# Half of the put DMAs behind the blocks, alternating lookups, and a new order of small steps on ScalarE and VectorE

## The chip, the cores and the metric

One core of a Trainium2 chip runs the whole program. The metric is the time on the device in microseconds (us). TensorE (PE) does the matrix products, ScalarE (ACT), VectorE (DVE) and GpSimd (POOL) the rest; SyncE (SP) issues most of the plain DMAs, GpSimd all the indirect ones. Each engine works through its own instructions in order, and they meet at semaphores.

## The reference

`x` is 100000 x 256 in float32. There are 125000 edges, sorted by destination: 100000 self loops and 25000 others. Two layers of a graph network, a residual and a layer norm:

```
def _sage_conv(x, src, dst, Wl, bl, Wr, num_nodes):
    agg = segment_sum(x[src], dst);  cnt = segment_sum(1, dst)
    mean = agg / maximum(cnt, 1)
    out = mean @ Wl.T + bl + x @ Wr.T
    return out / maximum(norm(out, axis=-1), 1e-12)
h = relu(_sage_conv(x, ...W1...));  h = _sage_conv(h, ...W2...)
result = layernorm(x + h)
```

## The kernel before

A node whose only edge is its self loop needs no gather: its mean is its own row, so both layers are one product with the sum of the two weights. The kernel computes all 100000 nodes in this dense way, and the nodes that have other edges a second time, from lists of their edges, in "blocks" of 8 columns of 128 edges (CB = 8, HB = 4 is half of them; here nb = 25 blocks).

`dense_and_first` runs the dense work of both layers and the first layer of the blocks. The dense work goes in 65 iterations (TRI) of 6 steps (PAIRS), each step two tiles of 128 rows. In step u TensorE multiplies layer 1 of step u + 1 into `ps_z1`, then layer 2 of step u - 1 into `ps_z2`, then transposes the h rows of step u into `ps_hT`. ScalarE's `step` copies hT, makes the relu of h (it waits for `z1_normed`), does `deviation` (a root for the layer norm), seeds the next `ps_z1` with the bias, and takes the squares and roots of both norms. VectorE's `step` does `residual`, `normalise`, and `norm_1`, the inverse norm of the next h rows.

The iterations come in stages: 5 early ones, 14 in which the edges are listed (`passes`), 3 between, 26 beside the 25 blocks (`with_columns`), 16 plain dense ones, and the last with the tail. Beside the blocks each step k also has a share of a block, by the tables SUM (VectorE sums gathered rows of a column), TURN (means, and transposes of them), MULTIPLY (copies `colT`, products, squares of their norm) and FINISH (VectorE's `inverse_norms` make `col_rn`, ScalarE's `finish` writes `col_out` and frees `ps_col`); a table's k above 5 is the next iteration's. A product of a pair waits for its copied colT and for the finish of the pair before, since both share a bank. GpSimd's order within a block is: the 8 gathers of the next block's records, then for each column q from 7 to 0 a gather of x rows (`gathered`), one of own rows (`own`), and a put, which writes the number of the node's slot into `redirect`, at the node. It waits ahead of each column for TensorE's transposes of that column in the block before. `rows` on VectorE makes the indices of half a block (src_i, dst_i, slot_i, put_i).

Behind the last block GpSimd fills some rows with zeros, puts the entry of a crossing run, waits for all puts, and then looks up, block after block, where each edge's source lies: a cast of 8 columns of indices out of `kept` (r_idx), 8 indirect DMAs from `redirect` (r_got), a wait until they have landed, a copy to `hrow`. All engines then meet, semaphores are cleared, and `second_layer` begins: it gathers h rows by `hrow`, so it needs all lookups and all stores of h.

Of the kernel before, what the change touches and what calls it, by code (L numbers as in the profile page):

```python
# [61 lines left out]
def build_gnn(nc, x, xT, xT_tail, src, dst, w1l, b1, w1r, w2l, b2, w2r, out):  # L62
# [22 lines left out]
    with ctx:  # L85
# [14 lines left out]
        nb_i = sb("nb_i", [1, 8], I32)  # L100
# [65 lines left out]
def alone_wait(eng, sem, value, mark):  # L166


    eng.wait_ge(sem, value)
    eng.sem_inc(mark)  # L170
# [181 lines left out]
def dense_and_first(nc, stack, v, b):  # L352
# [24 lines left out]
    r_idx, r_got = sb("r_idx", [P, CB], I32), sb("r_got", [P, CB], I32)  # L377
# [9 lines left out]
    z1_seeded, bias1_in = sem("z1_seeded"), sem("bias1_in")  # L387
    z2_free, bias2_in = sem("z2_free"), sem("bias2_in")
# [5 lines left out]
    r_put, indices = sems("r_put", 2), sems("indices", 2)  # L394
# [5 lines left out]
    f_has, f_run, f_goes_on, l_has, l_dst = (edges[n] for n in ("f_has", "f_run", "f_goes_on", "l_has", "l_dst"))  # L400
    f_bases, base_of, f_sum = (edges[n] for n in ("f_bases", "base_of", "f_sum"))
# [22 lines left out]
    a_made, ends_made, ends_got, bases_step = map(sem, ("a_made", "ends_made", "ends_got", "bases_step"))  # L424
    scattered = sems("scattered_pass", PASSES)
    coming, coming_dst = sb("coming", [P, KEPT, CB]), sb("coming_dst", [P, CB])
    r_asked, r_found, r_kept = sem("r_asked"), sem("r_found"), sem("r_kept")
# [106 lines left out]
    with nc.Block() as block:  # L534
# [93 lines left out]
        def _(pool):  # L628
# [30 lines left out]
            listings = all_passes(pool)  # L659
            alone_wait(pool, listing_moved, 16, v["mark"])  # L660
# [11 lines left out]
            alone_wait(pool, ends_made, 1, v["mark"])  # L672
# [4 lines left out]
            def gather_records(i):  # L677
                alone_wait(pool, e_made, i + 1, v["mark"])
                for q in range(CB):
                    nc.gpsimd.indirect_dma_start(got[:, q, :], None, v["recs"],  # L680
                                                 bass.IndirectOffsetOnAxis(v["e_idx"][:, q:q + 1], 0)).then_inc(rec_got, 16)

            gather_records(0)
            with pool.Fori(0, nb) as i:
                pool.wait_ge(conv_step, 5 * i + 4)
                gather_records(i + 1)
                for q in reversed(range(CB)):

                    if q % HB == HB - 1:
                        alone_wait(pool, indices[q < HB], i + 1, v["mark"])  # L690
# [6 lines left out]
                    nc.gpsimd.indirect_dma_start(v["redirect"], bass.IndirectOffsetOnAxis(v["put_i"][:, q:q + 1], 0),  # L697
                                                 v["slot_i"][:, q:q + 1], None,
                                                 bounds_check=N - 1, oob_is_err=False).then_inc(r_put[q < HB], 16)
# [22 lines left out]
            pool.wait_ge(kept_made, nb + 1)  # L722
            for half in range(2):
                alone_wait(pool, r_put[half], 16 * HB * nb, v["mark"])
            with pool.Fori(0, nb) as i:
                nc.gpsimd.tensor_copy(r_idx[:], kept[:, bass.ds(i, 1), 0, :].rearrange("p o c -> p (o c)")).then_inc(r_asked, 1)
                alone_wait(pool, r_asked, i + 1, v["mark"])
                for q in range(CB):
                    nc.gpsimd.indirect_dma_start(r_got[:, q:q + 1], None, v["redirect"],  # L729
                                                 bass.IndirectOffsetOnAxis(r_idx[:, q:q + 1], 0)).then_inc(r_found, 16)  # L730
                pool.wait_ge(r_found, 16 * CB * i + 16 * CB)
                nc.gpsimd.tensor_copy(v["hrow"][:, bass.ds(i, 1), :].rearrange("p o c -> p (o c)"), r_got[:]).then_inc(r_kept, 1)
                pool.wait_ge(r_kept, i + 1)
# [88 lines left out]
        def _(act):  # L822
# [12 lines left out]
            act.dma_start(bias1[:], bass.AP(v["b1"].tensor, 0, [[0, P], [0, 2], [1, D]])).then_inc(bias1_in, 16)  # L835
            act.dma_start(bias2[:], bass.AP(v["b2"].tensor, 0, [[0, P], [0, 2], [1, D]])).then_inc(bias2_in, 16)
# [55 lines left out]
            def step(i, k, now=None, before=None, early=False, total=None, seeded=2):  # L892
                u = PAIRS * i + k
                delayed(act, i, k, 1, early, lambda: copy_hT(u))
                act.wait_ge(z1_normed, u + 1)
# [23 lines left out]
                if isinstance(u, int) and u == 0:  # L919
                    act.wait_ge(bias1_in, 16)  # L920
# [35 lines left out]
        def _(dve):  # L956
# [28 lines left out]
            def prepare(n):  # L985
# [20 lines left out]
                if n == 9:  # L1006
                    dve.wait_ge(bias2_in, 16)
                    dve.wait_ge(numbered, 1)
                    then(ve.tensor_tensor(v["key"][:], listed[:], pos1[:, 0:EPR], ALU.mult))
# [38 lines left out]
                if n == 20:  # L1048
# [5 lines left out]
                    then(ve.tensor_scalar(v["nb_i"][:, 3:4], v["nb_i"][:, 0:1], -1.0, None, ALU.add))  # L1054
                    ve.tensor_scalar(v["nb_i"][:, 2:3], nbi[:], float(FEWB), None, ALU.add).then_inc(nb_known, 1)
# [30 lines left out]
            def end_keys():  # L1086

                at = nc.s_assert_within(CB * nb_e[0] + 2 * CB - 1, 0, WIDE + 2 * CB - 1,
                                        skip_runtime_bounds_check_because="nb is at most MAXB")
                ve.tensor_copy(ends[:, 0:1], v["order"][:, bass.ds(at, 1)])  # L1090
                then(ve.tensor_copy(ends[:, 1:2], v["order"][:, 2 * CB:2 * CB + 1]))
                ve.tensor_scalar(ends_idx[:], ends[:], -1.0, 0.0, ALU.add, ALU.max).then_inc(ends_made, 1)
# [58 lines left out]
            def rows(i, half):  # L1151
# [3 lines left out]
                dve.wait_ge(r_put[half], 16 * HB * i)  # L1155
# [3 lines left out]
                ve.tensor_copy(v["dst_i"][:, part], coming_dst[:, part])  # L1159
                ve.tensor_scalar(v["slot_i"][:, part], v["slot_i"][:, part], float(P * CB), None, ALU.add)  # L1160
                ve.tensor_copy(v["put_i"][:, part], coming[:, 1, part]).then_inc(indices[half], 1)
# [54 lines left out]
            def step(i, k, now=None, before=None, early=False, total=None, seeded=2):  # L1216
# [447 lines left out]
```

## Time and profile before

| | |
|---|---|
| median of 3 runs | 2726.96 us (2726.0 to 2729.79) |
| the profiled execution, its time | 2729.53 us |
| its span, first to last instruction | 2727.9 us |
| busy over the span | PE 93%, weight loads 78%, DVE 87%, ACT 83%, POOL 60% |
| first block's cur copy to the last's | 588.3 to 1705.0 us |
| lookups, first cast to last hrow copy | 1719.35 to 2123.33 us |
| first VectorE instruction of layer 2 | 2162.46 us |

Times are from one profiled execution. An instruction's time overlaps that of the next one on its engine by a part, so the distance from start to start is what it costs in a full queue. "Idle before" is the time in which the engine stood ahead of an instruction, and the name behind the arrow is what ended it. A DMA that GpSimd issues shows the time of the issue, not that of the transfer.

### The profile page before, as it was taken

What the parts mean: (1) busy time and instruction counts of PE and PEld (TensorE: products, weight loads), DVE (VectorE), ACT (ScalarE), POOL (GpSimd) and SP (SyncE); (2) the same over time, 40 slices, a digit from 0 to 9 for tenths busy, and PEclk for the clock granted to TensorE, in tenths of its full rate; (3) what the DMA queues carried; (4) which work ended last, traced back from release to release, by engine and by line L of the source; (5) the groups of instructions that cost most, each with busy time, mean ns of one, the idle gap of its engine ahead of it and who ended that gap; (6) DMA issues with size and microseconds to landing.
All of it is one profiled execution on the core that took longest, in us unless ns stands there. A gap on an engine that the chain in (4) does not pass through costs nothing. (4 is left out here: it accounts for less than half of the span.)

```text
span 2727.9 us, 62981 instructions
## 1 busy us (share of the span) xinstructions
PE 2546.7 (93%) x13172; PEld 2124.6 (78%) x13172; DVE 2372.0 (87%) x9130; ACT 2274.7 (83%) x8180; POOL 1640.4 (60%) x1718
## 2 busy tenths in 40 slices
PE   7999999999999999999999999999999698888886
PEld 6777777777888888888888888888888577777775
DVE  6989999998888888888888888899999799899896
ACT  6888888888888888888888888999999577777775
POOL 1035555547777777777777774454445267777775
PEclk9999999999999999999999999999999899999998
DMA  6677767677777777777777777777777566666663
GB/s 213 233 247 236 231 234 238 227 264 243 247 244 232 242 251 232 237 249 231 246 242 242 237 244 241 247 264 267 268 261 265 192 184 190 190 187 191 190 188 111
DMA packets 297254, 625.82 MB, mean 229 GB/s; under 512 B 65402, under 2 KB 170105, under 8 KB 297190
## 3 DMA queue, kind: packets, MB, share of 16 engines
q1 hardware_dynamic: 200832, 492.73, 53.2%
q0 software_dynamic: 65760, 104.47, 14.0%
q10 hardware_dynamic: 30598, 27.94, 3.1%
q8 instruction: 20, 0.33, 0.1%
q14 instruction: 44, 0.36, 0.0%
HBM read 340.08 MB, written 288.51 MB: 230 GB/s over the span
## 5 line engine op out<-in xcount | busy, mean ns | idle before, releaser
L760 PE MATMUL ps_z2b<-w2s_sb,hT 128*128 128x256 f32 x1560 | 376.3, 384 | 6.2 <-ACT hT L890 2.8
L760 PE MATMUL ps_z1a<-w1s_sb,xT_tile 128*128 128x256 f32 x1568 | 375.0, 382 | 3.4 <-DMA xT_tile<-xT 3.0
L665 POOL DMA_INDIRECT listing<-a_val,a_idx x224 | 218.1, 974 | 266.1 <-DVE a_idx L1262 204.5
L760 PE MATMUL ps_z2a<-w2s_sb,hT 128*128 128x256 f32 x1568 | 373.9, 381 | 4.1 <-ACT hT L890 2.5
L760 PE MATMUL ps_z1b<-w1s_sb,xT_tile 128*128 128x256 f32 x1560 | 372.0, 382 | 4.2 <-issue 3.5
L760 PEld LDWEIGHTS ps_z2b<-w2s_sb,hT 128*128 128x128 f32 x1560 | 289.0, 190 | 68.6 <-ACT hT L890 28.2
L760 PEld LDWEIGHTS ps_z2a<-w2s_sb,hT 128*128 128x128 f32 x1568 | 293.9, 190 | 58.6 <-ACT hT L890 17.0
L1207 DVE TENSOR_SCALAR o_tile<-o_tile,mv,rstd 128x256 f32<-128x256 f32 x782 | 303.3, 429 | 14.4
L760 PEld LDWEIGHTS ps_z1a<-w1s_sb,xT_tile 128*128 128x128 f32 x1568 | 283.6, 191 | 37.8 <-DMA xT_tile<-xT 3.7
L760 PEld LDWEIGHTS ps_z1b<-w1s_sb,xT_tile 128*128 128x128 f32 x1560 | 283.0, 191 | 36.5 <-issue 4.0
L1188 DVE BATCH_NORM_STATS2 stats<-o_tile 128x6 f32<-128x256 f32 x782 | 294.5, 419 | 13.4
L693 POOL DMA_INDIRECT gathered<-x,src_i x200 | 195.4, 977 | 119.1 <-PE ps_colT L284 62.6
L1418 POOL DMA_INDIRECT gathered<-h_all,get_idx x200 | 201.3, 1007 | 102.7 <-issue 44.2
L1424 POOL DMA_INDIRECT out<-col_out,put_idx x200 | 211.9, 1060 | 76.5 <-issue 58.2
L890 ACT COPY hT<-ps_hT 128x512 f32<-128x512 f32 x391 | 223.7, 572 | 23.4 <-issue 14.1
L697 POOL DMA_INDIRECT redirect<-slot_i,put_i x200 | 205.7, 1029 | 61.2 <-issue 60.9
L680 POOL DMA_INDIRECT got<-edge_records,e_idx x208 | 197.4, 949 | 73.1 <-issue 59.3
L729 POOL DMA_INDIRECT r_got<-redirect,r_idx x200 | 190.9, 954 | 79.9 <-issue 61.3
L797 PE MATMUL ps_hT<-ident,h_tile 128*128 128x128 f32 x1564 | 235.0, 273 | 1.6 <-ACT h_tile L899 1.3
L282 PE MATMUL ps_colT<-ident,mean 128*128 128x128 f32 x804 | 162.6, 284 | 77.3 <-ACT mean L274 76.0
L695 POOL DMA_INDIRECT own<-x,dst_i x200 | 191.5, 957 | 62.3 <-issue 47.7
L797 PEld LDWEIGHTS ps_hT<-ident,h_tile 128*128 128x128 f32 x1564 | 191.9, 141 | 32.6 <-ACT h_tile L899 4.1
(216 smaller groups left out, 6768.5 us busy)
## 6 DMA issues: line engine op xcount, KB each, us to landing
xT_tile<-xT SPq DMA_DIRECT2D x195, 512.0 KB, 5.1
x_tile<-x SPq DMA_DIRECT2D x195, 512.0 KB
h_all<-h_tile SPq DMA_DIRECT2D x195, 512.0 KB
out<-o_tile SPq DMA_DIRECT2D x195, 512.0 KB
self_x<-own ACTq DMA_DIRECT2D x201, 128.0 KB
h_all<-col_out SPq DMA_DIRECT2D x201, 128.0 KB
own<-h_all SPq DMA_DIRECT2D x201, 128.0 KB
x_own<-self_x SPq DMA_DIRECT2D x201, 128.0 KB
```

What stands on the lines that cost most here:

```text
L665: nc.gpsimd.indirect_dma_start(listed_at, bass.IndirectOffsetOnAxis(a_idx[n][:, q:q + 1], 0), a_val[n][:, q:q + 1], None, bounds_check=P * ...
L680: nc.gpsimd.indirect_dma_start(got[:, q, :], None, v["recs"], bass.IndirectOffsetOnAxis(v["e_idx"][:, q:q + 1], 0)).then_inc(rec_got, 16)
L693: nc.gpsimd.indirect_dma_start(b["gathered"][:, q, 0:D], None, x, bass.IndirectOffsetOnAxis(v["src_i"][:, q:q + 1], 0)).then_inc(s["gather ...
L695: nc.gpsimd.indirect_dma_start(b["own"][:, q, 0:D], None, x, bass.IndirectOffsetOnAxis(v["dst_i"][:, q:q + 1], 0)).then_inc(s["own"][q], 16)
L697: nc.gpsimd.indirect_dma_start(v["redirect"], bass.IndirectOffsetOnAxis(v["put_i"][:, q:q + 1], 0), v["slot_i"][:, q:q + 1], None, bounds_ ...
L760: last = te.matmul(z[:, r, :], aT[:, r, h, :], w[:, h, :], start=False, stop=(r == 1 and h == H - 1), skip_group_check=seeded)
L797: last = te.transpose(ps_hT[:, r, h * P:(h + 1) * P], ht[k // 2][:, 2 * (k % 2) + r, h * P:(h + 1) * P], ident[:])
L890: se.copy(hT[:].rearrange("p r h c -> p (r h c)"), ps_hT[:].rearrange("p r c -> p (r c)")).then_inc(hT_copied, 1)
L1188: last = ve.bn_stats(stats[:, r, :], ot[t][:, j + r, :])
L1207: last = ve.tensor_scalar(ot[t][:, j + r, :], ot[t][:, j + r, :], mv[:, par, r, 0:1], rstd[:, r:r + 1], ALU.subtract, ALU.mult)
L1418: nc.gpsimd.indirect_dma_start(b["gathered"][:, q, 0:D], None, table, bass.IndirectOffsetOnAxis(get_idx[j // HB][:, q % HB:q % HB + 1], 0) ...
L1424: nc.gpsimd.indirect_dma_start(out, bass.IndirectOffsetOnAxis(put_idx[j // HB][:, q % HB:q % HB + 1], 0), b["col_out"][:, q, :], None, bou ...
```

## The change

Four things change.

- The puts of columns 7 to 4 (q of HB and above) leave the block loop. Behind the blocks `put_late` issues them for two blocks in turn, each with its own buffers for indices and slot numbers, which a cast and an add on GpSimd fill; the add counts on by two blocks; two adds ahead of them make the first values. VectorE makes slot_i and put_i only for columns 3 to 0.
- The lookups go by two sets of buffers: `get` of a block is issued ahead of the wait and copy (`keep`) of the block before. Both new runs go over an even number of blocks, 2 x pairs; pairs is made in `nb_i[8]`.
- ScalarE's `step` does `finish` and `deviation` ahead of the relu, where it did them behind it.
- VectorE's `step` does a step's first column sum ahead of `norm_1`; a second sum stays behind it.

Besides, a few semaphores are merged (the two biases' into one, `ends_made` into `e_made`).

```diff
@@ GpSimd, in the block loop
-                    nc.gpsimd.indirect_dma_start(v["redirect"], ...put_i[:, q:q + 1]...,
-                                                 v["slot_i"][:, q:q + 1], ...).then_inc(r_put[q < HB], 16)
+                    if q < HB:
+                        nc.gpsimd.indirect_dma_start(v["redirect"], ...put_i[:, q:q + 1]...,
+                                                     v["slot_i"][:, q:q + 1], ...).then_inc(r_put, 16)
@@ GpSimd, behind the blocks
-            pool.wait_ge(kept_made, nb + 1)
-            for half in range(2):
-                alone_wait(pool, r_put[half], 16 * HB * nb, v["mark"])
-            with pool.Fori(0, nb) as i:
-                nc.gpsimd.tensor_copy(r_idx[:], kept[:, bass.ds(i, 1), 0, :]...).then_inc(r_asked, 1)
-                alone_wait(pool, r_asked, i + 1, v["mark"])
-                for q in range(CB):
-                    nc.gpsimd.indirect_dma_start(r_got[:, q:q + 1], None, v["redirect"], ...).then_inc(r_found, 16)
-                pool.wait_ge(r_found, 16 * CB * i + 16 * CB)
-                nc.gpsimd.tensor_copy(v["hrow"][:, bass.ds(i, 1), :]..., r_got[:]).then_inc(r_kept, 1)
-                pool.wait_ge(r_kept, i + 1)
+            alone_wait(pool, kept_made, nb + 1, v["mark"])
+            def put_late(i, par, round):
+                if not isinstance(i, int):
+                    alone_wait(pool, late_put_out[par], 16 * HB * round, v["mark"])
+                nc.gpsimd.tensor_copy(late_put[par][:], kept[:, block_of(i), 1, HB:CB]...)
+                nc.gpsimd.tensor_scalar(late_slot[par][:], late_slot[par][:], float(2 * P * CB), None,
+                                        ALU.add).then_inc(late_made, 1)
+                alone_wait(pool, late_made, 3 + i, v["mark"])
+                for q in range(HB):
+                    nc.gpsimd.indirect_dma_start(v["redirect"], ...late_put[par][:, q:q + 1]...,
+                                                 late_slot[par][:, q:q + 1], ...).then_inc(late_put_out[par], 16)
+            def get(i, par, moves):
+                nc.gpsimd.tensor_copy(r_idx[par][:], kept[:, block_of(i), 0, :]...).then_inc(r_moved, 1)
+                alone_wait(pool, r_moved, moves, v["mark"])
+                for q in range(CB):
+                    nc.gpsimd.indirect_dma_start(r_got[par][:, q:q + 1], None, v["redirect"], ...).then_inc(r_found[par], 16)
+            def keep(i, par, round, moves):
+                alone_wait(pool, r_found[par], 16 * CB * round + 16 * CB, v["mark"])
+                nc.gpsimd.tensor_copy(v["hrow"][:, block_of(i), :]..., r_got[par][:]).then_inc(r_moved, 1)
+                alone_wait(pool, r_moved, moves, v["mark"])
...
+            for par in range(2):
+                alone_wait(pool, late_put_out[par], 16 * HB * pairs, v["mark"])
+            alone_wait(pool, r_put, 16 * HB * nb, v["mark"])
+            get(0, 0, 1)
+            get(1, 1, 2)
+            keep(0, 0, 0, 3)
+            with pool.If(pairs > 1):
+                with pool.Fori(1, pairs) as i:
+                    get(2 * i, 0, 4 * i)
+                    keep(2 * i - 1, 1, i - 1, 4 * i + 1)
+                    get(2 * i + 1, 1, 4 * i + 2)
+                    keep(2 * i, 0, i, 4 * i + 3)
+            keep(2 * pairs - 1, 1, pairs - 1, 4 * pairs)
@@ ScalarE, step
                 delayed(act, i, k, 1, early, lambda: copy_hT(u))
+                for block, j in beside(FINISH, k, now, before):
+                    finish(block, j)
+                delayed(act, i, k, 3, early, lambda: deviation(i, k, (k + 1) % 2))
                 act.wait_ge(z1_normed, u + 1)
...
                 last.then_inc(h_made, 1)
-                for block, j in beside(FINISH, k, now, before):
-                    finish(block, j)
-                delayed(act, i, k, 3, early, lambda: deviation(i, k, (k + 1) % 2))
@@ VectorE, rows
-                dve.wait_ge(r_put[half], 16 * HB * i)
+                if half:
+                    dve.wait_ge(r_put, 16 * HB * i)
...
@@ VectorE, step
                 delayed(dve, i, k, 3, early, lambda: normalise(i, k, (k + 1) % 2))
+                sums = [(block, j) for block, columns in beside(SUM, k, now, None) for j in columns]
+                for block, j in sums[:1]:
+                    col["column_sum"](dve, block, j)
                 if not is_tail(i):
                     norm_1(u + 1)
+                for block, j in sums[1:]:
+                    col["column_sum"](dve, block, j)
-                for block, columns in beside(SUM, k, now, None):
-                    for j in columns:
-                        col["column_sum"](dve, block, j)
@@ VectorE, prepare: pairs - 1 into nb_i[8]
+                    then(ve.tensor_scalar(nbi2[:], v["nb_i"][:, 0:1], 1.0, None, ALU.add))
+                    then(ve.tensor_scalar(nbi2[:], nbi2[:], 1, None, ALU.logical_shift_right))
+                    then(ve.tensor_scalar(v["nb_i"][:, 8:9], nbi2[:], -1.0, None, ALU.add))
```

## Rows read from the trace of the kernel before

**Rows 1.** Busy us of each engine in two stretches, and instructions; beside blocks, then dense.

```profile
1000.00:1340.00 340.00, 331.36 (x1743) 278.93 (x1742) 288.22 (x1140) 291.29 (x1041) 243.07 (x249) 1.00 0.74 240
...
1900.00:2120.00 220.00, 219.39 (x1109) 187.25 (x1108) 205.05 (x775) 212.55 (x831) 106.86 (x133) 1.00 0.79 266
```

**Rows 2.** Timeline of VectorE, cur copies: start us, us; three blocks apart.

```profile
1048.80 0.19 DVE L1164 COPY cur<-coming 128x40 f32<-128x40 f32 x1
...
1179.98 0.19 DVE L1164 COPY cur<-coming 128x40 f32<-128x40 f32 x1
```

**Rows 3.** Groups of GpSimd over the span: busy us, mean ns, then idle before.

```profile
L697 POOL DMA_INDIRECT redirect<-slot_i,put_i x200 | 205.7, 1029 | 61.2 <-issue 60.9 <-PE ps_colT L284 0.3
...
L693 POOL DMA_INDIRECT gathered<-x,src_i x200 | 195.4, 977 | 119.1 <-PE ps_colT L284 62.6 <-issue 55.9 <-DVE coming L1146 0.3
```

**Rows 4.** Waits beside the blocks, 640 to 1705: us in total, times, longest.

```profile
PE ps_col L300 <- ACT colT L291: 22.0, 24, 1.1
...
DVE q L204 <- ACT rt L885: 38.4, 74, 0.8
```

**Rows 5.** Timeline of ScalarE in step k = 2 of one block.

```profile
1282.42 0.59 ACT L890 COPY hT<-ps_hT 128x512 f32<-128x512 f32 x1 [0.23 <-PE ps_hT L797]
...
1283.48 0.84 ACT L899 ACTIVATE h_tile<-ps_z1a,rn 128x256 f32<-128x256 f32 x2 [0.48 <-DVE rn L207]
...
1285.12 0.84 ACT L874 ACTIVATE col_out<-ps_col,col_rn 128x256 f32<-128x256 f32 x2 [0.80 <-DVE col_rn L207]
...
1285.85 0.29 ACT L859 ACTIVATE rt<-mv,ln_eps 128x2 f32<-128x2 f32 x1
...
1286.04 1.07 ACT L291 COPY colT<-ps_colT 128x512 f32<-128x512 f32 x2
```

**Rows 6.** Timeline of VectorE in the same block, steps k = 0 and 1.

```profile
1273.94 0.17 DVE L204 RECIPROCAL q<-rt 128x2 f32<-128x2 f32 x1 [0.56 <-ACT rt L885]
...
1279.28 0.34 DVE L1160 TENSOR_SCALAR slot_i<-slot_i 128x4 int32<-128x4 int32 x1
...
1279.42 0.21 DVE L204 RECIPROCAL q<-rt 128x2 f32<-128x2 f32 x1
...
1283.35 0.48 DVE L224 SCALAR_TENSOR_TENSOR acc<-acc,cur,gathered 128x257 f32<-128x257 f32 x1
...
1284.73 0.15 DVE L204 RECIPROCAL col_q<-col_rt 128x2 f32<-128x2 f32 x1
```

**Rows 7.** Timeline of GpSimd where the lookups begin.

```profile
1713.52 1.01 POOL L719 DMA_INDIRECT redirect<-f_num,f_put  x1 [2.78 <-issue]
...
1719.35 0.18 POOL L726 CAST r_idx<-kept 128x8 int32 x1 [4.82 <-DMA redirect<-f_num,f_put]
...
1735.81 0.97 POOL L729 DMA_INDIRECT r_got<-redirect,r_idx  x1 [0.79 <-POOL r_idx L726]
```

**Rows 8.** Timeline at the junction: GpSimd, SyncE's queue, VectorE.

```profile
2123.33 0.19 POOL L732 COPY hrow<-r_got 128x8 int32 x1 [5.36 <-DMA r_got<-redirect,r_idx]
...
2156.82 0.59 SPq L444 DMA_DIRECT2D h_all<-col_out  x1
...
2162.46 0.27 DVE L1548 MEMSET acc<- 128x257 f32 x1 [6.46 <-PEq L333]
```

**Rows 9.** Timeline of ScalarE and TensorE in the dense stretch.

```profile
1899.48 0.84 ACT L899 ACTIVATE h_tile<-ps_z1b,rn 128x256 f32<-128x256 f32 x2
...
1901.50 0.60 PE L797 MATMUL ps_hT<-ident,h_tile 128*128 128x128 f32 x4
```

**Rows 10.** Groups of GpSimd's lookups over the span; the first row is min/median/max ns.

```profile
L729 POOL DMA_INDIRECT r_got<-redirect,r_idx x200: 940/944/1103, 1720.3 to 2117.0; - x100
...
L729 POOL DMA_INDIRECT r_got<-redirect,r_idx x200 | 190.9, 954 | 79.9 <-issue 61.3 <-POOL r_idx L726 18.5
...
L726 POOL CAST r_idx<-kept 128x8 int32 x25 | 4.9, 195 | 14.5 <-POOL hrow L732 9.7 <-DMA redirect<-f_num,f_put 4.8
...
L732 POOL COPY hrow<-r_got 128x8 int32 x25 | 4.7, 188 | 114.1 <-DMA r_got<-redirect,r_idx 114.1
```

More of the change, by code:

```diff
@@ L376, in dense_and_first @@
     stats, mv, rstd = sb("stats", [P, 2, 6]), sb("mv", [P, 2, 2, 2]), sb("rstd", [P, 2])
-    r_idx, r_got = sb("r_idx", [P, CB], I32), sb("r_got", [P, CB], I32)
+    r_idx, r_got = ([sb(f"{n}{par}", [P, CB], I32) for par in range(2)] for n in ("r_idx", "r_got"))
+    late_put, late_slot = ([sb(f"{n}{par}", [P, HB], I32) for par in range(2)] for n in ("late_put", "late_slot"))
     ps_hT, ps_z1 = pb("ps_hT"), [pb("ps_z1a"), pb("ps_z1b")]
@@ L659, in _ @@
             listings = all_passes(pool)
+            pairs = pool.value_load(v["nb_i"][0:1, 8:9], min_val=0, max_val=(MAXB + 1) // 2 - 1) + 1
             alone_wait(pool, listing_moved, 16, v["mark"])
@@ L671, in _ @@
             alone_wait(pool, record_out, 16 * PARTS, v["mark"])
-            alone_wait(pool, ends_made, 1, v["mark"])
+            alone_wait(pool, e_made, 1, v["mark"])
             for n in range(2):
@@ L677, in gather_records @@
             def gather_records(i):
-                alone_wait(pool, e_made, i + 1, v["mark"])
+                alone_wait(pool, e_made, i + 2, v["mark"])
                 for q in range(CB):
@@ L696, in _ @@
                                                  bass.IndirectOffsetOnAxis(v["dst_i"][:, q:q + 1], 0)).then_inc(s["own"][q], 16)
-                    nc.gpsimd.indirect_dma_start(v["redirect"], bass.IndirectOffsetOnAxis(v["put_i"][:, q:q + 1], 0),
-                                                 v["slot_i"][:, q:q + 1], None,
-                                                 bounds_check=N - 1, oob_is_err=False).then_inc(r_put[q < HB], 16)
+                    if q < HB:
+                        nc.gpsimd.indirect_dma_start(v["redirect"], bass.IndirectOffsetOnAxis(v["put_i"][:, q:q + 1], 0),
+                                                     v["slot_i"][:, q:q + 1], None,
+                                                     bounds_check=N - 1, oob_is_err=False).then_inc(r_put, 16)
             q = CB - 1
@@ new lines, in _ @@
+            for par in range(2):
+                nc.gpsimd.tensor_scalar(late_slot[par][:], v["slot0"][:, HB:CB], float(P * CB * (par - 2)), None,
+                                        ALU.add).then_inc(late_made, 1)
+            pool.wait_ge(late_made, 2)
+            for par in range(2):
+                put_late(par, par, 0)
+            with pool.If(pairs > 1):
+                with pool.Fori(1, pairs) as i:
+                    for par in range(2):
+                        put_late(2 * i + par, par, i)
@@ new lines, in _ @@
+            for par in range(2):
+                alone_wait(pool, late_put_out[par], 16 * HB * pairs, v["mark"])
[3 more added lines that the diff above has]
+            keep(0, 0, 0, 3)
+            with pool.If(pairs > 1):
+                with pool.Fori(1, pairs) as i:
+                    get(2 * i, 0, 4 * i)
+                    keep(2 * i - 1, 1, i - 1, 4 * i + 1)
+                    get(2 * i + 1, 1, 4 * i + 2)
+                    keep(2 * i, 0, i, 4 * i + 3)
@@ L1006, in prepare @@
                 if n == 9:
-                    dve.wait_ge(bias2_in, 16)
+                    dve.wait_ge(biases_in, 32)
                     dve.wait_ge(numbered, 1)
@@ L1091, in end_keys @@
                 then(ve.tensor_copy(ends[:, 1:2], v["order"][:, 2 * CB:2 * CB + 1]))
-                ve.tensor_scalar(ends_idx[:], ends[:], -1.0, 0.0, ALU.add, ALU.max).then_inc(ends_made, 1)
+                ve.tensor_scalar(ends_idx[:], ends[:], -1.0, 0.0, ALU.add, ALU.max).then_inc(e_made, 1)
             def end_records():
@@ L1158, in rows @@
                 ve.tensor_copy(v["src_i"][:, part], coming[:, 0, part])
-                ve.tensor_copy(v["dst_i"][:, part], coming_dst[:, part])
-                ve.tensor_scalar(v["slot_i"][:, part], v["slot_i"][:, part], float(P * CB), None, ALU.add)
-                ve.tensor_copy(v["put_i"][:, part], coming[:, 1, part]).then_inc(indices[half], 1)
+                if half == 0:
+                    ve.tensor_copy(v["dst_i"][:, part], coming_dst[:, part]).then_inc(indices[half], 1)
+                else:
+                    ve.tensor_copy(v["dst_i"][:, part], coming_dst[:, part])
+                    ve.tensor_scalar(v["slot_i"][:, part], v["slot_i"][:, part], float(P * CB), None, ALU.add)
+                    ve.tensor_copy(v["put_i"][:, part], coming[:, 1, part]).then_inc(indices[half], 1)
             def next_block(i):
```

34 lines of the change are left out of this document (21 added, 13 removed).

## The prediction

> **What bounds the kernel now.** I read the busy time by stretch first. In the stretch with blocks beside the dense rows TensorE is busy 331.4 of 340 us, in the dense stretch behind it 219.4 of 220 us [rows 1]. So TensorE sets the pace of layer 1, and all that it visibly idles beside the blocks is 8.64 us in 340. The reader should also see GpSimd fall from 243 of 340 us to 107 of 220 us: behind the blocks it does only the lookups, and they leave it idle half the time.
>
> The copies into cur give the period of a block: three in 131.18 us, 43.73 us each [rows 2]. TensorE's idle share of that is 43.73 x 8.64 / 340 = 1.11 us, or 28 us over the 25 blocks. That is the most that an order of work on ScalarE and VectorE can visibly give back.
>
> The busy groups of GpSimd beside the blocks say how near it is to being the pace-maker [rows 3]. A put takes 1.03 us and follows 0.30 us of idle: 1.33 us, eight of them a block. But GpSimd waited 62.6 us in all for the transposes of TensorE ahead of the gathers, 2.5 us a block. It is paced by TensorE and has room left.
>
> Then the waits of TensorE and VectorE beside the blocks [rows 4]: TensorE stood 22.0 us (24 times 0.92) for a copied colT, once in each block; VectorE stood 38.4 us (74 times 0.52) for the root of the next h rows' norm, three times a block. The timelines of ScalarE and VectorE [rows 5, 6] show why the first happens: in step k = 2 the relu starts at 1283.48 after 0.48 us of waiting, the pair's finish at 1285.12 after 0.80 us more, and the copies of colT at 1286.04, late.
>
> Last the junction of the two layers. GpSimd's lookups run from 1719.35 [rows 7] to the last hrow copy at 2123.33, while SyncE issues its last store of layer 1 at 2156.82 and VectorE's first memset of layer 2 comes at 2162.46 [rows 8]. So the lookups, which the second layer needs, are hidden today with roughly 37 us to spare. This margin is what the change must be held against.
>
> **The change, part by part.**
>
> *Half of the puts leave the block.* Four DMA issues of 1.33 us go, 5.3 us of GpSimd's work a block. What covers them today is TensorE's pace: GpSimd already waits 2.5 us a block there, and will now wait about 7.8 us. Worth 0. With them go VectorE's slot_i and put_i for that half: the slot_i instruction starts at 1279.28 and the next step's first one at 1279.42, so 0.14 us a block, and it goes from just the stretch in which VectorE is late (below).
>
> *Finish and deviation ahead of the relu, first column sum ahead of the norm.* In step 2 the finish cannot start until col_rn is there, and VectorE makes col_rn behind both the norm of the next rows and the column sum, whichever comes first. The finish thus starts no earlier by itself, and the relu, 0.73 us from start to start (as the finish pair, of the same shape, from 1285.12 to 1285.85) [rows 5], now stands between it and the copies of colT instead of ahead of both: 0.73 us lost. Against it: the column sum (1283.35 to 1284.73, 1.38 us) goes ahead of a norm for which VectorE stood 0.56 us at 1273.94 in step 0 [rows 6]. Put first, it fills that wait, and VectorE comes 0.56 us earlier into the long run of instructions at the end of which col_rn stands. With the 0.14 us above: 0.73 - 0.56 - 0.14 = +0.03 us a block, about +1 us over 25. Bounds: all of the seen idle returned, -28 us; none of VectorE's gain arriving, +0.73 x 25 = +18 us. I take +1.
>
> In the steps without columns only the deviation moves. It takes 0.19 us from start to start (1285.85 to 1286.04) [rows 5], by which the relu comes later. The relu at 1899.48 runs 0.84 us, to 1900.32, and TensorE wants it at 1901.50 [rows 9]: cover of 1.2 us against 0.19. Worth 0. If that cover were gone, 0.19 us a step over some 235 such steps would be 45 us; TensorE's 0.6 us of idle in 220 says it isn't.
>
> *What is put behind the blocks.* nb is 25 (200 puts by eight), so pairs is 13 and both new runs go over 26 blocks. Everything here is serial on GpSimd, and nothing of GpSimd's runs beside it.
>
> A late put block: a cast (0.19), an add (no such row; bounded by 0, overlapping the cast, and by a copy's 0.19; I take 0.19 as it is the same kind of small instruction), 0.79 us until the first DMA as ahead of a block's first lookup at 1735.81 [rows 7], four puts of 1.03 with three gaps of 0.30, and 0.40 us to the next cast as behind the hrow copy (9.7 us in 24) [rows 10]. 0.19 + 0.19 + 0.79 + 4.12 + 0.90 + 0.40 = 6.59 us, times 26 = 171.3 us. Its wait for the puts of two blocks before is covered by 6.6 us of the other block's issue, against 5.83 us from an issue to its landing (1713.52 to 1719.35) [rows 7].
>
> A lookup block: a cast 0.19, 0.79, eight issues of 0.954 with seven gaps of 0.30 [rows 10], then 0.40 + 0.19 + 0.40 around the hrow copy: 11.70 us, times 26 = 304.2 us. What goes is the wait for the landing, 114.1 us in 25 blocks [rows 10], 4.56 us each; what comes is a 26th block. Before, 25 blocks took 404 us.
>
> Walk: first cast at 1719.35, plus about 0.65 for the two adds on late_slot and their wait, 1720.0; puts to 1891.3; the last landing, 5.83 us behind an issue that starts 1.43 us before that, at 1895.7; lookups 304.2 us more, 2199.9; the last lookups' landing, of whose 4.56 us the copy of the block before hides 1.0, 3.6 us. GpSimd ends at 2203.5.
>
> By the Trainium skill (DMA: Bandwidth & Descriptors, Rules for kernel authors) a DMA is issued early and its semaphore waited on late, so that its fixed cost overlaps; its section on the anatomy of one DMA gives about 2.0 us for that cost. The sum by that figure as an estimate: 25 x 2.0 = 50 us saved by alternating. The trace's 114.1 us is larger, and the sum above goes by it.
>
> Today the layer's last store is issued at 2156.82, and 5.6 us later VectorE starts layer 2. I take 3.6 us of these for the landing (an estimate; it lies between 0 and 5.6), so 2.0 us go by between the last engine's end and layer 2. Then VectorE starts at 2205.5 in place of 2162.46: **+43 us**. TensorE idles through it, and nothing behind it changes. What makes pairs is three small VectorE instructions, under 1 us, once; the joined wait for the two biases is met once, in the first step, and takes the place of two that the trace shows no stop at.
>
> Sum: +43 at the junction, +1 beside the blocks: +44. The profiled execution has a span of 2727.9 and a time of 2729.5, so 2773.5; it lies 2.6 us above the median of the runs, 2726.96, so 2771 by that. I say **2774 us**.
>
> Its own range: the put block lies between 6.3 us (the add hidden, and no idle to the next cast but 0.30) and 7.2 us (one more wait of 0.40 and some for the loop), -8 to +16; the gap ahead of the hrow copy between 0 and 0.8 us, -10 to +10. Together 2756 to 2800.
>
> **The rivals.**
>
> 1. *The tail stays hidden* (not slower). It decides at the price per block on GpSimd. From 1720.0 to the landing of the last store at about 2160.4, less 8.0 us of landings, 432 us are there for 26 blocks: 16.6 us each. I need 6.59 + 11.70 = 18.29. For it speaks that the bare issues, 4 x 1.33 + 8 x 1.25 = 15.4 us, would fit; against it that the 0.79 and 0.40 us around each small copy recur in every block of the trace. Then only the block stage is left, +1: 2730, or down to 2702 if the whole seen idle came back. Chance 0.07: 0.04 no change, 0.03 faster.
>
> 2. *The relu is truly late.* VectorE's 0.56 us does not reach step 2, because another wait catches it. Then +18 us beside the blocks and the tail behind it: 2792. For it speaks that ScalarE then has no work left to fill its wait for col_rn, in any of the four steps with a finish; against it that VectorE's rows from 1279.28 to 1284.73 show no idle time that could swallow the gain [rows 6]. Chance 0.12.
>
> 3. *GpSimd's issues stretch beside VectorE.* If all 312 issues of the tail cost the 1.103 us of the longest lookup, not 0.954 [rows 10], that is 0.15 x 312 = +47 us: 2821. Against it: the median of 200 is 0.944, beside a VectorE that is busy 93% of the time. Chance 0.05. The Trainium skill (SBUF — State Buffer, A bandwidth-pool intuition that's wrong) has such a mechanism: a VectorE instruction in a two-port mode locks GpSimd out of writing descriptors, and a DMA of 0.62 us took about 3.1 us. The trace's longest, 1.103 us, disagrees with that size here.
>
> **How the numbers follow.** The forecast has 0.76; the rivals 0.07, 0.12 and 0.05. Eight in ten: from the forecast's low end, 2756, past rival 2 to 2806; this leaves out rivals 1 and 3 and the edges. Slower by over 0.2% (5.5 us, about what a measurement of this kernel can tell from no change): 0.76 + 0.12 + 0.05 = 0.93; within 0.2%: 0.04; faster: 0.03.
>
> **What would show it.** Right: the last hrow copy near 2205, behind the last store; 104 late puts in some 172 us; hrow copies 11.7 us apart on average; a long wait of VectorE and TensorE at the junction, on GpSimd; cur copies still 43.7 us apart; TensorE's wait for colT in step 2 still about 0.9 us. Wrong: hrow copies under 10 us apart, or a block period that moves by over 0.5 us; then the term for the tail or for the relu fails.

## The result, and the profile after

The changed kernel took 2756.99 us, median of four runs (2754.34 to 2765.84), the kernel before on the same chip 2728.08 us: ratio 1.0112, 95% interval 1.0088 to 1.0136. The profiled execution is the longest of the four, 2765.84 us with a span of 2764.2. Run again beside other kernels, the change gave 2758.49 us (2757.82 to 2763.47), ratio 1.0116 (1.0101 to 1.0132), its profiled execution a span of 2757.5. It is slower by 29 to 31 us; 44 to 47 us were forecast.

The two stretches of [rows 1] and a third at the junction of the layers, in the same columns:

```profile
1000.00:1340.00 340.00, 333.30 (x1749) 280.19 (x1747) 284.25 (x1129) 290.60 (x1042) 212.84 (x221) 1.00 0.74 241
1900.00:2120.00 220.00, 218.84 (x1093) 182.49 (x1092) 205.16 (x763) 213.12 (x818) 152.51 (x191) 1.00 0.76 261
2164.00:2200.00 36.00, 0.00 (x0) 0.00 (x0) 1.04 (x4) 0.00 (x0) 16.24 (x21) 0.50 0.09 28
```

Beside the blocks TensorE is busier by 1.9 us in 340 and GpSimd has shed 30 us. In the dense stretch GpSimd is busy 152.5 us instead of 106.9, and TensorE does 16 matmuls fewer. At the junction TensorE does nothing for 36 us, at a granted clock of 0.50, the 1.2 GHz level, while GpSimd alone works.

GpSimd's timeline, against [rows 7] and [rows 8]: the first late put block, the turn to the lookups, and the last lookup block.

```profile
1719.59 0.55 POOL L759 TENSOR_SCALAR late_slot<-slot 128x4 int32<-128x4 int32 x2 [8.38 <-issue]
1720.21 0.19 POOL L735 CAST late_put<-kept 128x4 int32<-128x4 f32 x1
1720.46 0.22 POOL L736 TENSOR_SCALAR late_slot<-late_slot 128x4 int32<-128x4 int32 x1
1721.58 1.20 POOL L740 DMA_INDIRECT redirect<-late_slot,late_put  x1 [0.90 <-POOL late_slot L736]
...
1725.64 0.97 POOL L740 DMA_INDIRECT redirect<-late_slot,late_put  x1 [0.30 <-issue]
1726.59 0.22 POOL L735 CAST late_put<-kept 128x4 int32<-128x4 f32 x1
...
1882.56 0.98 POOL L740 DMA_INDIRECT redirect<-late_slot,late_put  x1 [0.30 <-issue]
1887.49 0.19 POOL L746 CAST r_idx<-kept 128x8 int32<-128x8 f32 x1 [3.95 <-DMA redirect<-late_slot,late_put]
...
2174.80 0.21 POOL L755 COPY hrow<-r_got 128x8 int32 x1
2175.26 0.19 POOL L746 CAST r_idx<-kept 128x8 int32 x1 [0.26 <-POOL hrow L755]
...
2185.95 0.20 POOL L755 COPY hrow<-r_got 128x8 int32 x1
2188.42 0.19 POOL L755 COPY hrow<-r_got 128x8 int32 x1 [2.26 <-DMA r_got<-redirect,r_idx]
2201.86 0.97 POOL L1474 DMA_INDIRECT gathered<-h_all,get_idx  x1 [13.24 <-DVE get_idx L1647]
```

The first late cast is at 1720.21 (forecast 1720.0). Put blocks are mostly 6.24 us apart (casts at 1726.59, 1732.85, 1739.09), 6.28 us on average. Lookup blocks are 11.51 us apart on average; no copy but the last waits for a landing. The last hrow copy lies at 2188.42, where the kernel before had it at 2123.33.

What the engines of the layer-1 block do at its end (us from the start at the row's end):

```profile
L537 SPq DRAIN  x1: 7/7/7, 2168.4 to 2168.4; - x1
L537 POOLq COMPARE_BRANCH  x1: 41/41/41, 2188.8 to 2188.8; - x1
L537 POOLq DRAIN  x1: 7917/7917/7917, 2189.0 to 2189.0; - x1
L537 SPq EVENT_SEMAPHORE  x1: 17/17/17, 2197.1 to 2197.1; - x1
```

SyncE reaches the end at 2168.4; GpSimd at 2189.0, and there it drains for 7.92 us before anyone is released. Then the semaphores are cleared, and VectorE starts layer 2:

```profile
2199.54 0.27 DVE L1604 MEMSET acc<- 128x257 f32 x1 [34.96 <-PEq L333]
```

In the kernel before, the same instruction is there, in cover: it starts at 2123.9, while SyncE comes to the block's end at 2159.8.

```profile
L534 POOLq DRAIN  x1: 7182/7182/7182, 2123.9 to 2123.9; - x1
...
L534 SPq DRAIN  x1: 7/7/7, 2159.8 to 2159.8; - x1
```

The waits between 640 and 1705, against [rows 4]:

```profile
DVE col_q L204 <- ACT col_rt L315: 119.6, 54, 2.8
POOL gathered L697 <- PE ps_colT L284: 116.9, 27, 5.3
...
PE ps_col L300 <- ACT colT L291: 16.2, 24, 0.9
```

TensorE's wait for colT fell from 22.0 to 16.2 us, and VectorE's for the h rows' root, 38.4 us before, is gone from the list. The block became shorter by about as much as TensorE waits less: 4.6 us over 24 blocks.

### The profile page after: what moved, and what is told of

Same layout as the page of the kernel before. It is cut to its first block and busy times, and to the rows that moved or that the text cites. A ratio compares the mean times of both kernels' runs of the same rounds, so it can differ in the third digit from the quotient of the medians.

```text
span 2764.2 us, 63200 instructions
## 1 busy us (share of the span) xinstructions
PE 2556.1 (92%) x13172; PEld 2122.0 (77%) x13172; DVE 2365.3 (86%) x9081; ACT 2294.6 (83%) x8180; POOL 1657.6 (60%) x1786
## 5 line engine op out<-in xcount | busy, mean ns | idle before, releaser
L1242 DVE BATCH_NORM_STATS2 stats<-o_tile 128x6 f32<-128x256 f32 x782 | 294.5, 419 | 13.4
L749 POOL DMA_INDIRECT r_got<-redirect,r_idx x208 | 197.8, 951 | 79.9 <-issue 59.5
L311 ACT ACTIVATE col_junk<-ps_col 128x256 bf16<-128x256 f32 x402 | 150.5, 380 | 100.6 <-PE ps_col L302 100.6
L274 ACT ACTIVATE mean<-sum,inv 128x256 f32<-128x256 f32 x402 | 183.3, 511 | 51.5 <-DVE inv L245 51.4
```

Source lines behind the costliest of these rows:

```text
L749: nc.gpsimd.indirect_dma_start(r_got[par][:, q:q + 1], None, v["redirect"], bass.IndirectOffsetOnAxis(r_idx[par][:, q:q + 1], 0)).then_inc ...
L1242: last = ve.bn_stats(stats[:, r, :], ot[t][:, j + r, :])
```

## The experiments

To compare kernels I cut each profiled execution at three instants: the second cur copy, the last one 24 blocks later, and layer 2's first gather. The parts are the start, the blocks, the dense rows with the junction, and layer 2; "SyncE" is when SyncE's queue comes to the end of layer 1.

```
kernel        start   24 blocks (one)  to layer 2  layer 2   span   SyncE
before        655.0  1050.0 (43.75)      459.8     563.1   2727.9  2159.8
changed       658.7  1045.4 (43.56)      497.8     562.3   2764.2  2168.4
after_again   657.4  1045.0 (43.54)      497.5     557.6   2757.5  2166.5
reorder_only  658.1  1057.3 (44.05)      468.7     563.2   2747.3  2179.1
act_only      654.3  1069.5 (44.56)      466.4     562.1   2752.4  2185.3
fin_ahead     653.2  1071.8 (44.66)      458.5     562.7   2746.2  2178.5
dve_only      653.7  1044.9 (43.54)      459.4     562.2   2720.2  2153.0
alt_only      654.8  1050.5 (43.77)      461.5     564.9   2731.7  2161.5
tail_only     656.5  1044.3 (43.51)      504.4     559.8   2765.0  2157.6
late_serial   656.0  1045.0 (43.54)      575.2     558.6   2834.8  2157.0
two_late_dve  658.8  1044.2 (43.51)      463.2     563.1   2729.3  2161.2
f_put_later   658.5  1044.8 (43.53)      496.5     559.1   2758.9  2166.3
no_drain      657.8  1045.4 (43.56)      496.9     561.9   2762.1  2166.8
no_drain_both 656.0  1045.3 (43.55)      490.2     563.2   2754.7  2164.8
```

The block column repeats to 0.03 us between kernels that share the blocks' code. The start spreads over 5.6 us and layer 2, in which nothing is changed, over 7.3 us, so a total of one execution says less than the parts.

**Both orders alone.** The kernel before, with ScalarE's and VectorE's new orders:

```
-    relu; finish; deviation
+    finish; deviation; relu
...
-    norm_1(u + 1); column_sum(all of the step)
+    column_sum(first of the step); norm_1(u + 1); column_sum(the others)
```

> The kernel before with the two new orders alone (ScalarE: finish and deviation ahead of the relu; VectorE: first column sum ahead of the norm); GpSimd as before. Theory of the tail: the lookups stay hidden, cur copies come 43.5 to 43.8 us apart (43.75 before, 43.56 in the whole change), the dense iterations keep their 24.1 us, and the time stays within 6 us of the kernel before. Rival, the relu is late everywhere: the dense stretch behind the blocks slows as it does in the whole change (TensorE gives 862 instead of 882 instructions in 175 us), about 9 us over that stretch, and the time rises by 8 us or more.

2743.24 us, ratio 1.0053 (1.0039 to 1.0066): 15 us slower. The rival was right. Half lies in the blocks (+0.30 us each), half behind them (+8.9 us). The step "+1 us" of the prediction does not hold for the orders alone; the next three kernels take them apart.

**ScalarE's order alone, VectorE's order alone, the finish alone.**

> The kernel before with ScalarE's new order alone: finish and deviation ahead of the relu; VectorE's order, puts and lookups as before. Theory (ScalarE's wait for its own relu, which the deviation used to fill, now stands open in each of its steps): the dense steps cost the 8.9 us that both orders together cost, the relu-late steps of the blocks 0.1 to 0.3 us a block, in all 2736 to 2745 us. Rival (VectorE's column sum ahead of the norm is what costs, as it makes the norm late): within 3 us of the kernel before.

> The kernel before with VectorE's new order alone: a step's first column sum ahead of the next norm. Theory (the sum fills the wait ahead of the norm): within 3 us of the kernel before, or up to 5 us faster; the wait of VectorE for the root falls from 38 us to under 10. Rival (the norm comes late in steps 1 to 5 of a block, by up to 0.56 us each): 5 to 15 us slower, dense rows unchanged.

The third keeps the deviation where it was:

```
-    relu; finish; deviation
+    finish; relu; deviation
```

> The kernel before with only the finish moved ahead of the relu; the deviation stays between the relu and the seed. Theory (exposed wait): the dense rows have no finish, so they run as before (steps of 3.84 to 3.9 us); in the blocks only the three steps with a finish change, by at most 0.1 us each: 2725 to 2733 us. Rival (the finish ahead of the relu makes the relu and with it TensorE late): 25 blocks by 0.3 us and more, 2736 us or above.

act_only 2756.03 us, ratio 1.0103 (1.0088 to 1.0119); dve_only 2721.83 us, ratio 0.9976 (0.9966 to 0.9986); fin_ahead 2747.73 us, ratio 1.0065 (1.0051 to 1.0079). act_only lies 11 us above what was expected: the dense part (+6.6 us to layer 2) is about as expected, the blocks cost 0.81 us each instead of 0.1 to 0.3. dve_only gained slightly more than the 5 us expected at most. For fin_ahead the rival was right: the finish ahead of the relu costs 0.9 us a block, 22 us over 24. It stalls ScalarE for col_rn (52.5 us in all, 18.1 before) with the relu behind it, and VectorE and TensorE get their wait in turn. The waits of fin_ahead between 640 and 1705:

```profile
DVE q L204 <- ACT rt L885: 52.9, 95, 0.8
ACT col_out L874 <- DVE col_rn L207: 52.5, 29, 2.6
...
PE ps_col L300 <- ACT colT L291: 40.1, 24, 2.1
```

TensorE's wait for colT went from 0.92 to 1.67 us a time, +0.75. In dve_only it is 17.4 us in all instead of 22.0, and that is most of what its blocks gain. VectorE's order takes 0.21 us a block off by itself and 0.51 us when the finish is ahead (44.56 to 44.05).

Behind the blocks it is the deviation that costs: act_only needs 466.4 us to layer 2, fin_ahead 458.5. ScalarE's dense steps in fin_ahead, with the deviation between the relu and the seed, which waits for that relu because it overwrites the tile that the relu reads:

```profile
1947.02 0.84 ACT L901 ACTIVATE h_tile<-ps_z1a,rn 128x256 f32<-128x256 f32 x2
1947.75 0.30 ACT L859 ACTIVATE rt<-mv,ln_eps 128x2 f32<-128x2 f32 x1
1947.93 0.60 ACT L922 COPY ps_z1a<-bias 128x512 f32<-128x512 f32 x1
...
1950.97 0.84 ACT L901 ACTIVATE h_tile<-ps_z1b,rn 128x256 f32<-128x256 f32 x2
```

and in act_only, with the deviation ahead of the relu:

```profile
1949.59 0.30 ACT L859 ACTIVATE rt<-mv,ln_eps 128x2 f32<-128x2 f32 x1
1949.79 0.83 ACT L902 ACTIVATE h_tile<-ps_z1a,rn 128x256 f32<-128x256 f32 x2
1950.65 0.59 ACT L922 COPY ps_z1a<-bias 128x512 f32<-128x512 f32 x1
...
1953.77 0.83 ACT L902 ACTIVATE h_tile<-ps_z1b,rn 128x256 f32<-128x256 f32 x2
```

From relu to seed it is 0.91 us with the deviation between and 0.86 us with nothing between: there the deviation costs 0.05 us, because it fills ScalarE's wait for its own relu. Ahead of the relu it costs 0.20 us. The step shown goes from 3.95 to 3.98 us. From 1900 to 2080 the mean of 44 steps goes from 3.94 to 4.03 us, and the shortest from 3.84 to 3.98. TensorE loses it a step further on: `copy_hT` comes later, and the weight loads of the layer-2 product wait for it. In the same 180 us, act_only and then fin_ahead:

```profile
PEld ps_z2b L760 <- ACT hT L890: 7.6, 23, 0.5
PEld ps_z2a L760 <- ACT hT L890: 4.9, 22, 0.2
```

```profile
PEld ps_z2b L760 <- ACT hT L890: 3.7, 13, 0.4
...
PEld ps_z2a L760 <- ACT hT L890: 0.2, 1, 0.2
```

Those waits are 12.5 us in act_only and 3.9 us in fin_ahead. The two busy rows of that stretch, in the same order:

```profile
1900.00:2080.00 180.00, 179.01 (x892) 149.20 (x891) 167.24 (x624) 174.25 (x668) 84.42 (x107) 1.00 0.78 262
```

```profile
1900.00:2080.00 180.00, 180.00 (x916) 154.45 (x915) 168.27 (x639) 174.89 (x687) 87.40 (x110) 1.00 0.76 266
```

TensorE is "busy" 179.0 of 180 us in the one and does 24 matmuls fewer: its busy share hardly shows the loss, its count does. A trace can lack some matmuls, but ScalarE's count says the same (668 against 687). Ahead of the blocks, where the deviation moved too, no such cost shows: the two starts are 654.3 and 653.2 us.

**The parts of the tail.** Alternating lookups alone, with all puts in their block:

```
+    get(2 * i, 0, 4 * i)
+    keep(2 * i - 1, 1, i - 1, 4 * i + 1)
+    get(2 * i + 1, 1, 4 * i + 2)
+    keep(2 * i, 0, i, 4 * i + 3)
```

> The kernel before with the alternating lookups alone (26 blocks), all puts inside the blocks, old orders. Theory of the tail: the lookups take 26 x 11.4 = 296 us and end near 2022 instead of 2123, all of it hidden, and the time is that of before within 5 us. Rival, denser indirect DMAs slow the dense rows beside them: the iterations between 1720 and 2020 get longer than 24.1 us, by up to 0.6 us each, and the time rises by up to 7 us.

Late puts with the lookups as they were, and late puts with alternating lookups, both with the old orders:

```
-            with pool.If(pairs > 1):
-                with pool.Fori(1, pairs) as i:
-                    get(2 * i, 0, 4 * i)
...
+            with pool.Fori(0, nb) as i:
+                get(i, 0, 2 * i + 1)
+                keep(i, 0, i, 2 * i + 2)
```

> The late puts alone, with lookups one block at a time as before, old orders. Theory of the tail with a drain: puts 1720 to 1887, lookups 25 x 16.16 = 404 us to 2291, then GpSimd's drain of 7 to 8 us and 2.6 us to layer 2, which starts near 2302 instead of 2162: 139 us more, about 2867 us. Theory without the drain as a cost of the tail: about 8 us less, 2859 us. Rival, the dense rows and not GpSimd end the layer: no more than 2766 us.

> The whole change without the two new orders. Theory of the tail: GpSimd's run behind the blocks is the same, 167 us of puts and 301 us of lookups, its start is set by the end of the blocks, and the time equals that of the whole change within 6 us. Rival, the new orders carry part of the loss: the time is nearer to the kernel before, by 8 us or more. Its dense iterations beside late puts and lookups tell whether GpSimd's DMAs (24.7 us an iteration as in the whole change) or the new order of ScalarE (24.1 us here) slow them.

alt_only 2732.14 us, ratio 1.0019 (1.0010 to 1.0029): its last hrow copy is at 2019.1, 104 us earlier than before, and nothing waits for it. It is still 4 us slower than before, 1.7 of them between the blocks and layer 2 and 1.8 in layer 2; why was not found. late_serial 2837.12 us, ratio 1.0396 (1.0380 to 1.0413); last hrow copy at 2263.1. tail_only 2767.29 us, ratio 1.0145 (1.0130 to 1.0161); last hrow copy at 2191.8. In both SyncE comes to layer 1's end at 2157 to 2158, earlier than before, so the whole loss is GpSimd's tail outlasting it. late_serial ends 22 to 30 us below what was expected: its copies of hrow waited 3.2 us each for the landing instead of the 4.56 us of before. Beside the dense rows (1905 to 2150) 16 of them waited 4.1 us each, behind the dense rows (from 2160) the last seven 1.6 us each.

```profile
L755 POOL COPY hrow<-r_got 128x8 int32 x25 | 4.7, 189 | 79.8 <-DMA r_got<-redirect,r_idx 79.8
```

tail_only misses its expectation, the whole change's time within 6 us: it is 9 to 10 us slower. Its way to layer 2 is 6.8 us longer than in the changed kernel: 4.0 us of that is GpSimd's idle time ahead of its first add (12.42 against 8.38 us), 2.5 us the lookups (303.4 against 300.9 us).

These two kernels also show what fewer puts, and the two VectorE instructions that go with them, do beside the blocks: -0.24 us a block in tail_only, -0.21 in late_serial, with the old orders. TensorE's wait for colT is 17.0 us in tail_only. VectorE's order alone and fewer puts alone thus reach the same 43.5 us, and no kernel here has a shorter block; whether that is a floor was not tested.

**The changed kernel again, and three edits to its tail.**

> The changed kernel, unaltered, to have it beside the others on one chip. Theory (the end is set by GpSimd's tail, and the orders cost nothing inside the whole change): ratio 1.011 to 1.014, 2757 to 2766 us; blocks 43.5 to 43.6 us apart, last row copy of the lookups 21 to 27 us behind the dense rows, about 8 us of drain behind it. Rival (the profiled execution of 2765.8 us is the true level, and the orders add to the tail): above 2766 us.

2758.49 us, as expected. Its blocks are 43.54 us long and SyncE ends 20 us ahead of the last hrow copy.

```
-            pool.wait_ge(f_put_out, 16)
             alone_wait(pool, kept_made, nb + 1, v["mark"])
...
             alone_wait(pool, r_put, 16 * HB * nb, v["mark"])
+            pool.wait_ge(f_put_out, 16)
             get(0, 0, 1)
```

> The changed kernel, in which GpSimd waits for the landing of its one put of the carried rows (issued just ahead of the late puts) behind the late puts instead of ahead of them. Theory (the 8.4 us of idle ahead of the first add are mostly this landing): about 5 to 6 us less, 2752 us; idle ahead of the first add 2.5 to 3.5 us. Rival (the idle is the engine's own start of new code, as it was 12.5 us in two other kernels with the same wait): no change, 2757 us.

2758.03 us, ratio 1.0110 (1.0092 to 1.0128). The idle time ahead of the first add is 7.6 us instead of 8.4: the landing, 2.1 us behind the issue in the changed kernel's trace, was not what it waited for. The indices in `kept` were not either: VectorE wrote the last of them at 1672.2. What it is stays open.

GpSimd's drain taken from layer 1's block, and then also from the small block that clears the semaphores:

```
-    with nc.Block() as block:
+    with nc.Block(no_gpsimd_drain=True) as block:
```

> The changed kernel, whose layer-1 block ends without GpSimd's drain (all of GpSimd's transfers are waited for by semaphore ahead of it); nothing else is changed. Theory (the drain of 7.9 us stands between the last row copy and layer 2, since GpSimd ends last): about 7.9 us less, 2750 us, and from the last row copy to the clearing of the semaphores under 1 us instead of 8.2. Rival (the drain waits for the landing of transfers that layer 2 or the next drain would wait for too): 2757 us, the 8 us come back at another place.

> The changed kernel with GpSimd's drain left out at the end of both the layer-1 block and the block that clears the semaphores; the one at the end of layer 2 stays. Theory (the drain of 7.9 us is what the first drain behind the lookups costs, wherever it stands, and layer 2's own end pays its 8.8 us in any case): the junction becomes about 8 us shorter, 2749 to 2751 us, the last drain stays at 8.8 us. Rival (layer 2's first gathers then wait for the same work of the queue, or the last drain grows by it): 2757 us or above.

no_drain 2762.74 us, ratio 1.0129 (1.0111 to 1.0146). All queues left layer 1 at 2187.5, and GpSimd then drained in the next block:

```profile
L333 POOLq DRAIN  x1: 7917/7917/7917, 2189.5 to 2189.5; - x1
```

The first drain behind the lookups pays, as the rival said. no_drain_both 2756.43 us, ratio 1.0109 (1.0092 to 1.0126). There the first gather follows the last hrow copy by 5.4 us instead of 13.4, and the drain at the very end of the kernel stays what it is (8.80 us before):

```profile
2186.09 0.19 POOL L755 COPY hrow<-r_got 128x8 int32 x1 [2.25 <-DMA r_got<-redirect,r_idx]
2191.49 0.97 POOL L1474 DMA_INDIRECT gathered<-h_all,get_idx  x1 [5.21 <-DVE get_idx L1647]
```

```profile
L1433 POOLq DRAIN  x1: 8815/8815/8815, 2745.7 to 2745.7; - x1
```

So the drain's place and price at the junction are shown, yet the median is only 2.1 us below after_again, not 8, and lies above the 2749 to 2751 us expected. The profiled execution has layer 2 at 563.2 us against 557.6. Six of the seven kernels with a hidden tail have 562 to 563 us there, the seventh 564.9; those with a late tail have 557.6 to 563.2, and the two executions of the changed kernel alone differ by 4.7 us there. Whether removing the drain gives its time back in layer 2 is open.

**Two late puts a block instead of four**, alternating lookups, VectorE's new order, ScalarE's old one:

```
 HB = CB // 2
+LQ = 6
+LN = CB - LQ
...
-                    if q < HB:
+                    if q < LQ:
```

> The kernel before with two puts a block of the eight behind the blocks instead of four, alternating lookups, and VectorE's new order; ScalarE's order stays as before. Theory (the change loses at the tail only because it is longer than the dense rows): put blocks of 3.7 us, 26 of them 96 us, then 301 us of lookups, ending near 2118 us, 35 us ahead of the last store and hidden with the drain; blocks as with VectorE's order alone or up to 0.12 us shorter: 2718 to 2723 us. Rival (late puts slow the dense rows, or the new start of the tail costs by itself): above 2726 us.

2730.79 us, ratio 1.0012 (1.0002 to 1.0023). That is above the expected 2718 to 2723 us, where the rival put it. The junction's loss is gone, as the theory says: GpSimd's last hrow copy is at 2135.8, its drain ends by 2144.3, SyncE's queue ends at 2161.2.

```profile
L539 POOLq DRAIN  x1: 7912/7912/7912, 2136.4 to 2136.4; - x1
...
L539 SPq DRAIN  x1: 7/7/7, 2161.2 to 2161.2; - x1
```

But it is 9 us slower than dve_only, 5.1 us of it in the start and 3.8 us in the dense stretch, and its blocks are no shorter (43.51 against 43.54). Why start and dense stretch are longer was not found. Put blocks cost 4.25 us (110.5 us for 26) instead of the 3.7 expected: with two puts in each, 12 of the casts stood 13.7 us in all for the puts of two blocks earlier. **The best version is dve_only: VectorE's first column sum ahead of the next norm and nothing else, 6 us faster than before (ratio 0.9976).**

## Why the prediction was right in direction and high in size

*The tail outlasts the dense rows: right.* The last hrow copy lies 20 us behind SyncE's end, VectorE and TensorE wait for GpSimd, and with a shorter tail (two_late_dve, alt_only) the loss goes away. Rival 1, a hidden tail, was wrong for four late puts, and its condition, 16.6 us a block, was the right one: a put and a lookup block took 17.8 us here and 15.8 us in two_late_dve. Today's room was smaller than "roughly 37 us": with the drain GpSimd is done at 2131.1, 28.7 us ahead of SyncE.

*The late put block, 6.59 us: too high by 0.31.* The term that was wrong is the idle time of 0.40 us between the last issue and the next cast, taken from a cast that waits for the hrow copy: ahead of all 26 late casts GpSimd stood 0.1 us in total. From the first late cast to the first lookup's it took 167.3 us (1720.2 to 1887.5); forecast was 175.7 (1720.0 to 1895.7): -8.

*The lookup block, 11.70 us: too high by 0.19.* Of the two gaps of 0.40 us around the hrow copy the one ahead of it is absent, since the copy waits for a landing long past; the other is still there, 0.43 us on average (10.4 us in 24). Two blocks of 13.1 us take part of the gain back. From the first cast to the last copy it is 300.9 us, forecast about 308: -7. Alternating did what was forecast: the waits for a landing shrink from 114.1 us [rows 10] to 2.3. The Trainium skill (DMA: Bandwidth & Descriptors, Rules for kernel authors) says to issue a DMA early and wait on its semaphore late; these rows agree.

*"2.0 us from the last engine's end to layer 2": the term that failed.* It took SyncE's path, an engine with nothing to drain, for GpSimd's. Behind GpSimd there are 0.4 us of branch, a drain of 7.92 us and 2.6 us of clearing and release: VectorE starts 10.9 us behind the last hrow copy's end, +9. The three errors leave VectorE's start at 2199.54, forecast 2205.5: +37.1 us instead of +43. That they partly cancel, -15 against +9, is luck.

*Beside the blocks, +1 us: -5 us.* The block fell by 0.19 to 0.21 us. Two parts of the sum were near: relu behind the finish +0.73, measured +0.81 to +0.91; column sum ahead -0.56, measured -0.51 in company (0.21 alone). The third was not: fewer puts, "worth 0", with VectorE's instructions -0.14, measured -0.49 in company of the orders and -0.24 without them. Two puts fewer beside dve_only's order, with VectorE's instructions kept, gave -0.03. Which of GpSimd's four issues and VectorE's instructions gives it was not separated. Rival 2 named a real cost: the relu is late, by the size given, wherever VectorE's order is not there to pay for it.

*The deviation ahead of the relu, "worth 0": wrong in mechanism.* I looked at TensorE's cover for the relu and not at what the deviation had filled, ScalarE's own wait ahead of the seed, nor at TensorE's weight loads, which wait for hT. It costs 7.9 us over the dense rows (act_only against fin_ahead). In the changed kernel it is hidden behind GpSimd's tail: SyncE ends at 2165 to 2168 instead of 2157 to 2158, still ahead of GpSimd. With a shorter tail it would be the loss.

*Rival 3, stretched issues: did not occur.* Lookups cost 951 ns on average, 954 before.

*What is left.* The repeated run is 29.6 us of span longer than before: start +2.4, blocks -5.0, to layer 2 +37.7, layer 2 -5.5. The prediction's low end, 2756, lies 1 us below the median; the junction's +38 alone would have given 2766. So the median lies inside the range only with help that was not forecast, the shorter blocks and layer 2. Why layer 2 is shorter in some kernels with a late tail (tail_only 559.8, late_serial 558.6) is open.

## What to carry to other kernels

Work moved off a paced stage onto a serial engine behind it must be held against the room left there, counted to the point at which the other engines are released, with that engine's own drain. Before an instruction is moved, look at what waits directly behind it on its own engine: a small independent instruction between another one and the one that must wait for it can be nearly free there and cost most of its length elsewhere. And when two edits touch one chain of waits, run each alone; here one was worth -6 us, its partner +28, and together they were +15.

## What the runs showed of the hardware

- GpSimd's drain behind its indirect transfers took 7.18 us between the layers in the kernels that look up 25 blocks one at a time, 7.91 to 7.92 us in those that look up 26 in turn from two sets of buffers (which of the two makes the difference was not separated), and 8.79 to 8.82 us at the end of the kernel. At the end of layer 1 TensorE's took 2.02, VectorE's 0.78, ScalarE's and SyncE's 0.01. Left out in one place it came whole in the next; a drain with nothing new behind it took 0.04 us.
- A ScalarE copy that had to wait for ScalarE's own relu started 0.86 us behind the relu's start with nothing between and 0.91 us with a small instruction between, which itself ran 0.30 us.
- The wait for a block's eight lookups to land was 4.1 us on average beside the dense rows and 1.6 us behind them (late_serial).
- A busy share of 0.995 hid a pace some 2% lower (892 matmuls against 916 in 180 us, steps of 4.03 against 3.94 us).
- GpSimd stood idle 7.6 to 8.6 us in six kernels, 12.4 us in two, ahead of its first small add behind the blocks, and 1.7 to 4.8 us ahead of the cast where there are no late puts. It was not the landing of the transfer before it; its cause was not found.
